# Graph network of four layers on one core: the table of packed edges stored in two halves, two bias additions split into groups

**Trace summary.** How to read it: one execution, slowest core, us unless ns; L and a number is a source line. 1 busy time by engine, 2 the same in 40 slices (tenths; PEclk the granted TensorE clock), 3 DMA queues, 4 the chain that set the end, 5 groups by cost and what they waited for, 6 DMA issues and landing times.

```text
span 958.9 us, 20995 instructions
## 1 busy us (share of the span) xinstructions
PE 853.5 (89%) x7785; PEld 783.6 (82%) x7785; DVE 639.7 (67%) x1766; ACT 509.8 (53%) x1029; POOL 518.0 (54%) x477
## 2 busy tenths in 40 slices
PE   2445988888998788999999999998999999999997
PEld 2345978888998788899998999977889888888886
DVE  7607998787877877688888889858653311115664
ACT  3413765655766556677777777843443011114863
POOL 4177777777777877777777777753110000023110
PEclk9767999999999999999999999999999999999999
DMA  5672656556765586666566666664246888884500
GB/s 153 179 176 63 180 166 177 161 171 193 209 183 166 155 148 200 170 171 182 165 184 166 172 183 167 176 194 146 69 154 232 317 287 300 299 287 144 161 23 25
DMA packets 117410, 169.14 MB, mean 176 GB/s; under 512 B 17287, under 2 KB 83485, under 8 KB 117306
## 3 DMA queue, kind: packets, MB, share of 16 engines
q1 hardware_dynamic: 99834, 137.67, 45.0%
q0 software_dynamic: 13872, 28.32, 13.4%
q10 hardware_dynamic: 3600, 1.77, 0.6%
HBM read 109.26 MB, written 58.45 MB: 175 GB/s over the span
## 4 chain that ended last, share of the span: by engine, by line
PE 40%; POOL 34%; issue 10%; DMA 10%; DVE 3%; ACT 2%; SPq 1%; ACTq 0%; DVEq 0%
POOL room L766 33%; PE ps L1870 14%; PE ps L1855 14%; DMA room<-p_rows,idx 7%; PE ps L1694 3%; DMA edge_windows<-room 3%; PE ps L1695 2%; PE ps L1839 2%; PE ps L1728 1%; PE ps L1708 1%; PE ps L1639 1%; ACT h L872 1%; POOL pair L766 1%; DMA ST<-in_src 1%; PE ps L1668 1%
## 5 line engine op out<-in xcount | busy, mean ns | idle before, releaser
L766 POOL DMA_INDIRECT room<-p_rows,idx x416 | 440.4, 1059 | 144.6 <-issue 120.1
L1694 PE MATMUL ps<-room,ident 128*128 128x128 f32 x832 | 175.1, 293 | 61.7 <-DMA room<-p_rows,idx 60.1
L1694 PEld LDWEIGHTS ps<-room,ident 128*128 128x128 f32 x832 | 130.9, 198 | 70.7 <-DMA room<-p_rows,idx 50.9
L1728 PE MATMUL ps<-room 128*128 128x100 bf16 x2400 | 169.3, 207 | 0.0
L1695 PE MATMUL ps<-room 128*128 128x128 f32 x832 | 166.0, 282 | 0.0
L1284 DVE TENSOR_TENSOR room<-room,Wp 128x800 bf16<-128x800 bf16 x300 | 155.4, 572 | 0.0
L903 ACT ACTIVATE g<-ps 128x512 f32<-128x512 f32 x104 | 62.2, 598 | 170.9 <-PE ps L1695 169.4
L1726 PE MATMUL ps<-room 128*128 128x100 bf16 x800 | 151.7, 208 | 0.0
L1728 PEld LDWEIGHTS ps<-room 128*128 128x128 bf16 x2400 | 147.9, 97 | 3.5
L1870 PE MATMUL ps<-room,h 128*128 128x256 f32 (+1 forms) x650 | 136.2, 371 | 0.0
L1870 PEld LDWEIGHTS ps<-room,h 128*128 128x128 f32 x650 | 119.2, 190 | 15.2
(11 more groups left out here) (193 smaller groups left out, 1137.3 us busy)
## 6 DMA issues: line engine op xcount, KB each, us to landing
weight_blocks<-room SPq DMA_DIRECT2D x100, 400.0 KB
room<-weight_blocks SPq DMA_DIRECT2D x12, 3200.0 KB
room<-dst_row SPq DMA_DIRECT2D x104, 128.0 KB
room<-count_blocks SPq DMA_DIRECT2D x8, 1600.0 KB
count_blocks<-room SPq DMA_DIRECT2D x100, 100.0 KB
room<-p_rows,idx POOLq DMA_INDIRECT x416
first_c<-count_blocks SPq DMA_DIRECT2D x4, 1600.0 KB
edge_windows<-room SPq DMA_DIRECT2D x1, 3328.0 KB
```

Source lines behind the costliest of these rows:

```text
L766: return pool.indirect_dma_start(to, None, table, bass.IndirectOffsetOnAxis(ap=at, axis=0))
L1694: pe.matmul(to, ident[:, :], G[:, n % GS, c, :], start=True, stop=False)
L1728: weighed = pe.matmul(bank(6 + hh)[:, at], lo, movw[:, k, a, i, :, t], start=a == 0, stop=a == PARTS - 1)
```

**Old kernel.**

| | us |
|---|---|
| median of 3 runs | 956.94 (954.84 to 957.54) |
| span of the profiled execution | 958.9 |
| TensorE matmul busy | 853.5 (89%) |
| VectorE busy | 639.7 (67%) |
| ScalarE busy | 509.8 (53%) |
| GpSimd busy | 518.0 (54%) |

**Reference program.**

```python
edge_index = jnp.stack([src, dst])
h = jnp.maximum(_layernorm(x, axis=-1), 0.0)
x = x + _L0_gnn_ref(h, edge_attr_2, mW1, mb1, mW2, mb2, uW1, ub1, uW2, ub2, gamma, beta, edge_index)
h = jnp.maximum(_layernorm(x, axis=-1), 0.0)
x = x + _L1_gnn_ref(h, src, dst, W1, b1, W2, b2)
h = jnp.maximum(_layernorm(x, axis=-1), 0.0)
x = x + _L2_gnn_ref(h, edge_index, edge_weight, W, bias)
h = jnp.maximum(_layernorm(x, axis=-1), 0.0)
x = x + _L3_gnn_ref(h, edge_index)

# _L0_gnn_ref, the layer with a product for each edge
msg_in = jnp.concatenate([x[src], x[dst], edge_attr], axis=-1)
msgs = jnp.maximum(msg_in @ mW1 + mb1, 0.0) @ mW2 + mb2
agg = jax.ops.segment_sum(msgs, dst, num_segments=num_nodes)
agg = agg / jnp.clip(cnt, 1.0)[:, None]
upd = jnp.maximum(jnp.concatenate([x, agg], axis=-1) @ uW1 + ub1, 0.0) @ uW2 + ub2
upd = upd + x
...
return (upd - mu) * jax.lax.rsqrt(var + LN_EPS) * gamma + beta
```

**Patch.** The SyncE queue stores the first 52 rows of packed edges (windows of quads 0 to 51) ahead of the loads of the first turns, as soon as the edges are packed; the other 52 follow when all P stores have landed. The gather of the windows waits for both. The bias of h0 is added in five groups of five tiles in turns 41 to 45 and that of x in five groups in turns 46 to 50, one group a turn, instead of one whole operation in turn 46 and one in turn 50. Two semaphores are merged, and one of the branch that isn't run here is split.

```diff
+    HALF = NQ // 2
...
             sp.wait_ge(s_eap, 1)
             sp.dma_start(ea_rows.rearrange("i (q e) -> q i e", e=QE), ea_r).then_inc(s_eas, 16)
+            win_rows = win_tab.rearrange("(q j) c -> q j c", j=32)
+            sp.wait_ge(s_pk, 2)
+            sp.dma_start(win_rows[0:HALF, :, :], windows_of(pw_i[0:HALF, :])).then_inc(s_pst, 16)
...
             for q in range(TS):
                 rows_of(q)
 
-            sp.wait_ge(s_pk, 2)
-            sp.wait_ge(ev["P"], NC)
-            sp.dma_start(win_tab.rearrange("(q j) c -> q j c", j=32), windows_of(pw_i)).then_inc(s_pst, 16)
+            sp.wait_ge(s_pt, 16 * NC)
+            sp.dma_start(win_rows[HALF:NQ, :, :], windows_of(pw_i[HALF:NQ, :])).then_inc(s_pst, 16)
...
                 if q == 2:
-                    pool.wait_ge(s_pst, 16)
-                    pool.wait_ge(s_sidx, 1)
+                    pool.wait_ge(s_pst, 32)
+                    pool.wait_ge(s_sidx, 2)
...
             def bias_h0(r):
                 dve.wait_ge(s_wt, 16 * NWT)
                 dve.wait_ge(mm["T0"], (r + 1) * NC)
-                dve.tensor_tensor(h[:, :, :], h[:, :, :], bias_of(B_U2, NT), ALU.add).then_inc(s_x0, 1)
+                bias_group(h, B_U2, range(NT)).then_inc(s_x0, 1)
+
+            def bias_group(a, slot, tiles):
+                ts = tiles_at(tiles)
+                return dve.tensor_tensor(a[:, ts, :], a[:, ts, :], bias_of(slot, len(tiles)), ALU.add)
 
             def bias_x(*slots):
                 for slot in slots:
-                    link(dve.tensor_tensor(x[:, :, :], x[:, :, :], bias_of(slot, NT), ALU.add))
+                    link(bias_group(x, slot, range(NT)))
+
+            def bias_in_sweep(q):
+
+                if q == 41:
+                    dve.wait_ge(s_wt, 16 * NWT)
+                    dve.wait_ge(mm["T0"], NC)
+                if 41 <= q < 41 + NG:
+                    done = bias_group(h, B_U2, range(GT * (q - 41), GT * (q - 40)))
+                    if q == 40 + NG:
+                        done.then_inc(s_x0, 1)
+                if 46 <= q < 46 + NG:
+                    done = bias_group(x, B_BE, range(GT * (q - 46), GT * (q - 45)))
+                    if q == 45 + NG:
+                        link(done)
+                if q == 51:
+                    link(dve.tensor_tensor(bc[:, B_L1, :], bc[:, B_L1, :], bc[:, B_L1B, :], ALU.add))
...
-                if q == 46:
-                    bias_h0(0)
-                if q == 50:
-                    bias_x(B_BE)
-                    link(dve.tensor_tensor(bc[:, B_L1, :], bc[:, B_L1, :], bc[:, B_L1B, :], ALU.add))
+                bias_in_sweep(q)
```

More of the change, by code:

```diff
@@ L309, in gnn_kernel @@
         s_lmm = sem("last_dst_spread")
-        s_nq = sem("quads_before_block")
         s_lg = sem("last_dst_gathered")
@@ L313, in gnn_kernel @@
         s_pst = sem("edge_windows_stored")
-        s_sidx = sem("windows_known")
+        s_sidx = sem("quads_before_block_then_windows_known")
         s_win = sem("windows_gathered")
@@ L381, in gnn_kernel @@
         z_set = sem("again_constants")
+        z_pad = sem("again_x_padded")
         z_x = sem("again_x_loaded")
@@ L693, in _ @@
                     .then_inc(z_x, 16)
-                sp.wait_ge(z_set, 1)
+                sp.wait_ge(z_pad, 1)
                 sp.dma_start(x[0:NR, NT - 1, :], x_in[128 * (NT - 1):N, :]).then_inc(z_x, 16)
@@ L768, in _ @@
             pool.wait_ge(s_lst, 16)
-            pool.wait_ge(s_nq, 1)
+            pool.wait_ge(s_sidx, 1)
             for g in range(GROUPS):
@@ L1189, in _ @@
             link(dve.tensor_scalar(nq_f[:, :], nq_f[:, :], float(NQ - 1), None, ALU.min))
-            dve.tensor_copy(nq_i[:, :], nq_f[:, :]).then_inc(s_nq, 1)
+            dve.tensor_copy(nq_i[:, :], nq_f[:, :]).then_inc(s_sidx, 1)
             norm(0, 0)(0)
@@ L1576, in _ @@
                 dve.wait_ge(s_out, 16 * NC)
-                dve.memset(x[:, NT - 1, :], 0.0).then_inc(z_set, 1)
+                dve.memset(x[:, NT - 1, :], 0.0).then_inc(z_pad, 1)
                 dve.memset(z_dsti[:, NCH - 1:NCH], PAD_DST).then_inc(z_set, 1)
@@ L1583, in _ @@
                 dve.wait_ge(z_ld, 16 * NLOADS)
-                dve.wait_ge(z_set, 5)
+                dve.wait_ge(z_set, 4)
                 link(dve.tensor_copy(z_dstf, z_dsti))
```

**Estimate beforehand.** The prediction took GpSimd's gathers, issued one after another, to bound the kernel, with TensorE nearly as busy but following. Terms of 5 + 0.6 + 2 = 7.6 us, counted as 7.5, gave 949.4 us, range 944.5 to 955.

**After the run.** New time over old: 0.9957, so close to no change.

The changed kernel takes 952.01 us (median of 20 runs, 949.23 to 956.81) where the kernel before, run beside it, takes 957.06 us (20 runs, 952.71 to 962.44). The ratio is 0.9957 with a 95% interval of 0.9942 to 0.9972: about 4.1 us (2.7 to 5.6) faster. It is the ratio of the means of the runs; the two medians lie 5.05 us apart. The profiled executions lie 10 us apart (spans 958.9 and 948.9 us), more than the medians, so no single difference of the two traces is the whole story.

The account below looks back on a forecast made before the run.

Parts of the forecast that it names:

- Direction, total and what bounds the kernel: Whole kernel: GpSimd's gathers bound it, 7.5 us gained; chances 0.85 faster by over 0.3%, 0.10 within, 0.05 slower.
- the store's: Start of the gathers: storing half the table early takes 5 us off the first gather and 0.6 us of table wait.
- the additions': Bias additions in the sweep: two whole ones stretch gathers by 5.5 us, ten groups by 3.5; 2 us taken back.
- With half the table ahead, the P rows land and the first gather starts at about 40 us: Ahead of the first gather: the early half drains before the last P rows, which land at about 40 instead of 45.16.
- 5 us off the first gather become 5 to 6 off the gather of the windows: First twelve gathers: the earlier start carries through, and the 0.61 us table wait goes, so windows come 5 to 6 us earlier.
- The starting point of that term: Kernel before: the last P store, handed over at 35.03 beside the whole 3.3 MB table, lands only at 45.16 us.
- The second half of the table, stored when the P rows have landed, is in time for the gather of the windows: Ahead of the windows' gather: second half starts at about 40, needs about 13 us, lands at 53, before twelve gathers end at 55.
- Splitting the additions gives 2 us: Bias additions: ten of some 0.75 us stretch gathers by 0.3 to 0.4 us each, 3.5 in all, against 5.5.
- The way to a slower kernel: P stores queue behind the undrained early half, landing after 45.16, and ten additions stretch more gathers than two: about 960 us.

**Why the forecast held in its range, and where its terms were off.**

The main cause of the measured gain is the splitting of the bias additions. GpSimd issues 416 gathers one after another and nearly never waits, so their lengths set the pace. An addition of 128x3200 f32 takes VectorE 3.48 us, and a gather issued while it runs is held until after its end (4.16 and 3.22 us instead of 0.95). With the ten groups alone the kernel took 953.17 us, ratio 0.9962 (0.9942 to 0.9982): some 3.6 of the 4.1 us. With the two additions left out altogether it took 952.31 us, ratio 0.9952. The split store alone took 955.98 us, ratio 0.9992 (0.9974 to 1.001): some 0.8 us. The intervals of the two parts, 1.7 to 5.5 us and -1.0 to 2.5 us, overlap a little, so that the additions carry the larger share is likely by the times and not certain. The stretch of 64 gathers around the additions bears it out in seven kernels: 84.6 us with none, 85.3 to 88.0 with groups, 90.4 to 92.6 with whole ones.

Point by point:

- **Direction, total and what bounds the kernel.** The forecast was 7.6 us, rounded to 7.5, and 949.4 us within 944.5 to 955. Measured were 952.01 us and 4.1 us (2.7 to 5.6) by the ratio. The time came into the range in part by luck: of the forecast's terms, the store's was too large by nearly 5 us, and the additions' too small by 1.6. That gathers pace the sweep held: over the 64 gathers around the additions, in all seven kernels, the length of the stretch was GpSimd's busy time plus 19.5 us.
- **With half the table ahead, the P rows land and the first gather starts at about 40 us.** This was too early. The early half raised the DMA engines' busy share from 0.54 to 0.86 between 24 and 35 us, the P stores took 6.0 us to land in the median instead of 3.2, and the last was handed over 1.13 us later and landed at 40.9. The first gather started at 41.65 us. The three kernels with the split table had it at 41.28 to 42.09.
- **5 us off the first gather become 5 to 6 off the gather of the windows.** This step failed. The forecast moved the first gather without looking at what VectorE does there. A memset of the sums on VectorE, which in the kernel before ended at 42.96 us, ahead of the first gather, now ran from 41.12 to 43.85, and the gather issued at 41.65 took 3.08 us. With the zeroing on ScalarE the same gather took 0.94 us, the windows were gathered at 56.33 instead of 58.77 us, and the median was 2.4 us lower. So of the 5.6 us forecast for the gather of the windows, 1.70 came: about 1.5 were lost to the later landing and 2.1 to the memset.
- **The starting point of that term.** The forecast took the first gather's 45.16 us for the landing of the last P store (44.4 us by the trace), and that for a property of the kernel before. It was one execution's. Three more kernels with the table undivided (ten groups alone, no additions, zeroing on ScalarE) had their first gather at 39.30, 38.25 and 38.44 us. What did not move was the table: the windows were gathered at 60.47, 60.19, 59.87 and 60.14 us, after waits of 0.61, 4.08, 3.91 and 7.02 us for it. The forecast treated the table as a wait of 0.61 us beside the P rows, where in three of four traces the table alone held the windows back, by some 4 to 7 us. So the store could give no more than the step from the table's landing to the end of twelve gathers. That was 1.70 us in the trace, and 1.1 to 1.4 against the three other kernels. The term was put at 5.6 us, and the split store alone gave some 0.8.
- **The second half of the table, stored when the P rows have landed, is in time for the gather of the windows.** Right: neither in the changed kernel nor with the windows gathered 2.4 us earlier still was there a wait for the table.
- **Splitting the additions gives 2 us.** The mechanism was right and the size probably too small: 3.6 us (1.7 to 5.5, which still holds the 2). The direct stretches were forecast well (3.5 us for ten groups, and 3.95, 2.7 and 4.5 in three traces; 5.5 for two whole ones). But the forecast took these as the whole cost. Over turns 40 to 55, the same stretch of 64 gathers, whole additions cost 5.8 to 8.0 us more than none, and groups 0.7 to 3.4. That the stretch beyond the direct one comes from other VectorE work bunched behind the long addition is argued from the order of the operations, not shown.
- **The way to a slower kernel: the P stores queue behind the early half and land later than before.** They did take longer in the median, but the last was handed over only about a microsecond later, and the first gather stayed ahead of 45.16 us. Against three of the four kernels with the table undivided (38.25 to 39.30 us), though, the split table made the first gather later by 2 to 4 us. The windows still came 1.1 to 1.7 us earlier, as the wait for the table was gone.

The traces tell how a gather is held. In five kernels nine gathers began within an addition of 3.48 us or within the memset of 2.73 us. Seven of them ended 0.8 to 0.9 us after it. The other two ended 1.3 us after it, which is 0.8 after the end of the short operation behind it. Of eight gathers that began 0.18 to 0.84 us ahead of such an operation, seven kept their 0.94 to 0.95 us. The eighth did not: in the kernel with the additions left out a gather began at 39.50 us, 0.37 ahead of the memset, and took 3.99 us.

```profile
39.50 3.99 POOL L766 DMA_INDIRECT room<-p_rows,idx  x1 [0.30 <-issue]
39.87 2.73 DVE L1238 MEMSET ST<- 128x3200 f32 x1 [0.61 <-issue]
```

Seven zeroing copies on ScalarE left the gathers beside them at 0.94 to 1.01 us.

The Trainium skill, SBUF — State Buffer, section "Who interferes with whom", says that VectorE and GpSimd share one pair of ports as an exclusive lock, that the operation issued first blocks the other, and that contention comes from that pair alone, of which ScalarE's ports are no part. The traces agree that the held gather waits for the end of VectorE's operation and that ScalarE's copies don't hold it. On the order they agree in seven of the eight cases above; the profile's start of a gather is not shown to be the moment at which it needs the ports. The same section says that an operation with both inputs in SBUF contends with a GpSimd instruction that reads SBUF. The traces agree: the f32 `tensor_tensor` additions held indirect gathers, whose indices lie in SBUF, for up to 4.37 us. It also says that a VectorE operation with at most one input in SBUF, outside the modes that use both port pairs, does not contend. The memset of 128x3200 f32, which reads nothing, held one for 3.08 us. For this memset the measurement decides, though no run here shows in which mode it ran.

What stays open: why the last P store landed at 45 us in one execution and at 38 to 39 in three others with the table undivided, and why the profiled executions lie 10 us apart where the medians lie 5. Between turns 4 and 40 alone the kernel before took 196.0 us and the changed one 194.4, with the same work. Over all seven traces that stretch runs from 194.4 to 198.3 us, and what follows the start of the last gather of P rows from 336.1 to 340.4, so single traces scatter by as much as the whole gain. Chance meetings of gathers and VectorE operations may make some of it; that is not shown. Open too is why the zeroing on ScalarE gains 4.8 us by its ratio where its trace accounts for 2.4.

**What to carry to other kernels.**

When two transfers meet ahead of one chain, ask which of the two lands last in every execution, not in the one profiled, since a gain on the other is capped by it. When a chain of GpSimd gathers is moved ahead, look at what VectorE runs at the new place, as much as at what the DMA engines carry. Where GpSimd's gathers set the pace, one long VectorE operation can cost more than the same work in small pieces; work moved to a ScalarE that is idle there left the gathers beside it almost as they were (0.94 to 1.01 us).

**What the runs showed of the hardware that I had not expected.**

- A memset, which reads nothing, holds an indirect DMA that GpSimd issues: 3.08, 2.60, 3.08 and 3.99 us for one gather in four kernels, 0.94 to 1.01 us with the zeroing on ScalarE. The one of 3.99 us had begun 0.37 us ahead of the memset.
- The early store slows not only the landing of others' stores but their handing over: on ScalarE's queue the issues of 256 KB P stores took 1.26 and 1.10 us after the change where they had taken 0.37, and the copies and evictions behind them moved by about a microsecond.
- The last P store's landing varied by 7 us between executions of kernels with the same start, while the 3.3 MB table behind it landed within 0.6 us of the same time.
